# An audio tower on one core: the first token tile's row lists are turned and copied ahead of the second tile's picks

**Trace summary.** How to read it: one execution, slowest core, us unless ns; L and a number is a source line. 1 busy time by engine, 2 the same in 40 slices (tenths; PEclk the granted TensorE clock), 3 DMA queues, 4 the chain that set the end, 5 groups by cost and what they waited for, 6 DMA issues and landing times.

```text
span 3864.9 us, 61530 instructions
## 1 busy us (share of the span) xinstructions
PE 3114.9 (81%) x20324; PEld 1878.1 (49%) x20324; DVE 2672.6 (69%) x12887; ACT 1369.0 (35%) x3570; POOL 2730.6 (71%) x2852
## 2 busy tenths in 40 slices
PE   7377888888888888888788888888888888887844
PEld 4134445454545545464554536455454645545533
DVE  4767757786877768686776768677676867767322
ACT  2123234333424333343434334343433434343413
POOL 0177677777777777777777777777777777777770
PEclk9689889898999989999998999989999989998855
DMA  3023233232323323242332324232232423223320
GB/s 87 13 60 102 69 82 95 61 111 60 109 70 91 88 69 104 61 118 61 93 85 74 105 54 119 60 95 84 75 104 54 118 60 97 74 74 97 107 54 9
DMA packets 139974, 309.16 MB, mean 80 GB/s; under 512 B 54700, under 2 KB 56748, under 8 KB 139270
## 3 DMA queue, kind: packets, MB, share of 16 engines
q0 software_dynamic: 91136, 186.83, 18.5%
q1 hardware_dynamic: 48518, 118.40, 9.9%
HBM read 304.04 MB, written 0.99 MB: 79 GB/s over the span
## 4 chain that ended last, share of the span: by engine, by line
POOL 60%; issue 20%; PE 9%; DVE 9%; ACT 2%; DMA 0%; SPq 0%; POOLq 0%; DVEq 0%; ACTq 0%
POOL rowbuf L1203 60%; PE psum L435 2%; DVE lw L637 1%; DVE kvn L643 1%; PE psum L1230 1%; DVE cr L896 0%; PE psum L1536 0%; DVE lw L839 0%; DVE i L835 0%; DVE qT L1269 0%; PE psum L1162 0%; DVE i L849 0%; DVE kT L1269 0%; PE psum L482 0%; PE psum L1507 0%
## 5 line engine op out<-in xcount | busy, mean ns | idle before, releaser
L1203 POOL DMA_INDIRECT rowbuf<-table,idxT x2848 | 2730.4, 959 | 1050.1 <-issue 866.4
L435 PE MATMUL psum<-half_sb 128*128 128x484 f16 x2494 | 672.5, 391 | 33.4 <-ACT pr L1033 25.0
L1526 PE MATMUL psum<-ranks,half_sb 128*128 128x512 f16 x512 | 204.4, 399 | 239.1 <-DVE qT L1269 117.0
L435 PEld LDWEIGHTS psum<-half_sb 128*128 128x128 f16 x2494 | 227.0, 102 | 318.0 <-issue 123.9
L1269 DVE SCALAR_TENSOR_TENSOR qT<-psum,actT 128x512 f32<-128x512 f32 x256 | 174.3, 681 | 196.0 <-ACT actT L1045 195.7
L1536 PE MATMUL psum<-qT,ring 128*128 128x242 f32 x1024 | 266.6, 385 | 0.0
L1536 PE MATMUL psum<-kT,ring 128*128 128x242 f32 x1024 | 262.0, 379 | 0.0
L1526 PEld LDWEIGHTS psum<-ranks,half_sb 128*128 128x128 f16 x512 | 49.5, 97 | 422.4 <-DVE qT L1269 241.2
L1045 ACT ACTIVATE sm<-psum 128x512 f32<-128x512 f32 x256 | 153.5, 600 | 265.1 <-PE psum L1522 265.1
L1230 PE MATMUL psum<-rowbuf,wmain 128*32 128x128 f32 x4608 | 187.6, 313 | 57.7 <-DMA rowbuf<-table,idxT 57.7
L1521 PE MATMUL psum<-score_hi,half_sb 128*128 128x512 f16 x512 | 201.2, 393 | 30.4 <-ACT actT L1045 29.8
(11 more groups left out here) (388 smaller groups left out, 6387.8 us busy)
## 6 DMA issues: line engine op xcount, KB each, us to landing
ring<-blocks SPq DMA_DIRECT2D x256, 384.0 KB
rowbuf<-table,idxT POOLq DMA_INDIRECT x2848
xwin<-x SPq DMA_DIRECT2D x32, 272.2 KB
xT_sb<-xT SPq DMA_DIRECT2D x32, 62.5 KB
const_sb<-const SPq DMA_DIRECT2D x1, 1227.0 KB
half_sb<-half SPq DMA_DIRECT2D x1, 1182.0 KB, 23.3
rowbuf<-lattice SPq DMA_DIRECT2D x1, 1024.0 KB, 15.7
out<-h SPq DMA_DIRECT2D x16, 60.5 KB
```

Source lines behind the costliest of these rows:

```text
L435: nc.tensor.matmul(ps[bank][:, 0:DENSE * T], half_of("sel"), half_of("sel", 0, DENSE * T), start=True, stop=True)
L1203: pool.indirect_dma_start(rowbuf[:, n % SLOTS, i], None, table, bass.IndirectOffsetOnAxis(ap=idxT[b % 2][:, at:at + 1], axis=0))\
L1526: nc.tensor.matmul(ps[5][:, 0:COLS], half_of("sel", 128 * j), ranks[:], start=True, stop=True)\
```

**Timings so far.**

- time, median of 3 runs: 3876.56 us (3870.14 to 3880.91)
- the profiled execution: 3866.71 us, its span 3864.9 us
- TensorE matmul busy: 3114.9 us (81%)
- VectorE busy: 2672.6 us (69%)
- ScalarE busy: 1369.0 us (35%)
- GpSimd busy: 2730.6 us (71%), of which the 2848 indirect DMAs 2730.4 us, 959 ns each
- chain that ended last: POOL 60%, issue 20%, PE 9%, DVE 9%, ACT 2%
- granted TensorE clock, mean: 0.897 of full speed

**Computes.**

```python
# L2_ffn: per token and head the 16 best of 64 x 64 product keys
scores, idx = top_k(sim, 16)                       # for both halves of the key
index = idx[0][..., :, None] + 64 * idx[1][..., None, :]
score = scores[0][..., :, None] + scores[1][..., None, :]
final_scores, pk_idx = top_k(score.reshape(..., 256), 16)
final_indices = take_along_axis(index, pk_idx)     # rows of keys_table and values_table
# their rows, weighted by softmax(final_scores), give k and v of an attention over the tokens
# L3_ffn: of each batch's tokens only the CAP = 120 with the largest router weight get the network's output
weights = x @ wr + br
_, idx = top_k(weights, 121); sel_idx = idx[:, :120]
processed = zeros_like(x).at[sel_idx].set(y * w_sel);  out = processed + x
```

**Modification.** For every batch behind the first, the first tile's lists are turned between the dense tiles 17 and 18, into PSUM bank 5, and copied to `idxT` in two pieces; VectorE waits for the turned lists ahead of the second tile's picks, and TensorE waits for the copies ahead of its next work. Behind the dense tiles only the second tile's lists are turned and copied. Besides, the key words of the second selection are put together in one pass less (the low bits of the score now lie at the bottom of the word), and the count in `cap_vector` uses accumulating instructions in place of a product and two reductions.

```diff
@@ front_vector
                 nc.vector.tensor_copy(idxf[:, t], idxF[:]).then_inc(s_pk_idx, 1)
+                if b and t == 0:
+                    dve.wait_ge(s_pk_idxT, seen(s_pk_idxT))
+                    nc.vector.tensor_copy(idxT[b % 2][PICKS:128, P - CHUNK:FETCHES], ps[5][PICKS:128, P:T])
+                    nc.vector.tensor_copy(idxT[b % 2][:, 0:P - CHUNK], ps[5][:, CHUNK:P]).then_inc(s_idx_ready, 1)
...
             if b:
-                dve.wait_ge(s_pk_idxT, seen(s_pk_idxT, 2))
-                nc.vector.tensor_copy(idxT[b % 2][:], ps[2][:, CHUNK:T]).then_inc(s_idx_ready, 2)
+                dve.wait_ge(s_pk_idxT, seen(s_pk_idxT))
+                nc.vector.tensor_copy(idxT[b % 2][0:PICKS, P - CHUNK:FETCHES], ps[2][0:PICKS, P:T]).then_inc(s_idx_ready, 1)
@@ pick_vector
-            nc.vector.tensor_scalar(kbits[:, 1], bits, 127, 15, ALU.bitwise_and, ALU.logical_shift_left)\
-                .then_inc(s_dve, seen.one())
             own = ci[:, 0:GATHERED]
-            nc.vector.tensor_tensor(own, own, low, ALU.bitwise_or).then_inc(s_dve, seen.one())
+            nc.vector.scalar_tensor_tensor(own, own, 7, low, ALU.logical_shift_left, ALU.bitwise_or).then_inc(s_dve, seen.one())
...
-            nc.vector.tensor_tensor(kbits[:, 1], kbits[:, 1], own, ALU.bitwise_or).then_inc(s_dve, seen.one())
+            nc.vector.scalar_tensor_tensor(kbits[:, 1], bits, 127, own, ALU.bitwise_and, ALU.bitwise_or).then_inc(s_dve, seen.one())
@@ cap_vector
-            nc.vector.tensor_tensor(b_sm[:, 1], b_sm[:, 0], own, ALU.mult).then_inc(s_dve, seen.one())
-            dve.wait_ge(s_dve, seen.steps)
-            nc.vector.tensor_reduce(cnt[:, t:t + 1], b_sm[:, 1], AX.X, ALU.add).then_inc(s_dve, seen.one())
+            nc.vector.scalar_tensor_tensor(b_sm[:, 1], b_sm[:, 0], 1.0, own, ALU.mult, ALU.mult, accum_out=cnt[:, t:t + 1])\
+                .then_inc(s_dve, seen.one())
...
-            nc.vector.scalar_tensor_tensor(b_sm[:, 1], b_sm[:, 0], cnt[:, t:t + 1], b_sm[:, 1], ALU.is_gt, ALU.add)\
-                .then_inc(s_dve, seen.one())
-            dve.wait_ge(s_dve, seen.steps)
-            nc.vector.tensor_reduce(cnt[:, 2 + t:3 + t], b_sm[:, 1], AX.X, ALU.add).then_inc(s_dve, seen.one())
+            nc.vector.scalar_tensor_tensor(b_sm[:, 1], b_sm[:, 0], cnt[:, t:t + 1], b_sm[:, 1], ALU.is_gt, ALU.add,
+                                           accum_out=cnt[:, 2 + t:3 + t]).then_inc(s_dve, seen.one())
@@ heads_tensor
                 dense_tensor(pe, seen, b + 1, range(8 * n, 8 * n + 2))
+                if n == 2 and seen.picks:
+                    early_tensor(pe, seen, b + 2)
...
+        def early_tensor(pe, seen, b):
+            pe.wait_ge(s_pk_idx, seen(s_pk_idx))
+            pe.wait_ge(s_d_masked, (b - 1) * TILES + 18)
+            ends_tensor(ps[5], idxf[:, 0], pads[0])
+            nc.tensor.transpose(ps[5][0:PICKS, tile(0)], idxf[:, 0], K("ident")[:, 0:P]).then_inc(s_pk_idxT, 1)
+            pe.wait_ge(s_idx_ready, 2 * b + 1)
@@ turned_tensor
-            for t in range(2):
+            for t in range(1 if b else 0, 2):
```

More of the change, by code:

```diff
@@ L100, in __init__ @@
         self.work, self.units, self.place = [], 0, 0
+        self.picks = False
         self.heads, self.dense, self.back, self.of, self.items, self.points = False, False, False, 0, 0, 0
@@ L119, in turn @@
         self.work, self.units, self.place, self.end = carried + main + last, 0, 0, k >= B
+        self.picks = 1 <= k < B
         self.heads, self.dense, self.items, self.points = 2 <= k < B + 2, 1 <= k <= B, 0, 0
@@ L941, in pick_vector @@
             upper, lower = best[:, 0].bitcast(u32), best[:, 1].bitcast(u32)
-            nc.vector.tensor_scalar(idxF[:].rearrange("p (h k) -> p h k", h=GATHERED), lower, ROWS_BITS - 1, None, ALU.bitwise_and)\
+            nc.vector.tensor_scalar(idxF[:].rearrange("p (h k) -> p h k", h=GATHERED), lower, 7, ROWS_BITS - 1,
+                                    ALU.logical_shift_right, ALU.bitwise_and)\
                 .then_inc(s_dve, seen.one())
-            nc.vector.tensor_scalar(sbits[:], lower, 15, 127, ALU.logical_shift_right, ALU.bitwise_and)\
+            nc.vector.tensor_scalar(sbits[:], lower, 127, None, ALU.bitwise_and)\
                 .then_inc(s_dve, seen.one())
@@ L1925 @@
         "own": tiles((i == j) * 1.0), "high_key": np.broadcast_to(np.tile(place, GATHERED).view(np.float32), (P, GATHERED * n_cand)),
-        "low_key": np.broadcast_to(np.bitwise_or.outer(np.arange(GATHERED, dtype=np.uint32) * NKV, place).reshape(-1).view(np.float32),
+        "low_key": np.broadcast_to(np.bitwise_or.outer(np.arange(GATHERED, dtype=np.uint32) * NKV << 7, place).reshape(-1).view(np.float32),
                                    (P, GATHERED * n_cand)), "cos": cos, "sin": sin,
```

**Predicted.** The prediction took GpSimd's row fetches to bound the kernel, 224.4 us a batch. Its sum was 3876.6 - 13.5 (waits) - 1.6 (counts at the end), about 3861.5 us; it predicted 3862 us, range 3852 to 3873.

**Effect.** Run time stayed within half a per cent, down by 0.4%.

| | before | changed |
|---|---|---|
| time, median of 6 runs | 3875.80 us (3870.14 to 3881.11) | 3859.09 us (3855.88 to 3859.82) |
| ratio of the runs | | 0.996, 95% interval 0.9947 to 0.9972 |
| the profiled execution | 3866.71 us | 3859.25 us, span 3857.5 us |
| GpSimd's fetches, busy, in that profile | 2730.4 us | 2735.5 us |
| last fetch starts, in that profile | 3780.01 us | 3773.42 us |

What follows compares the result with a forecast made beforehand.

Steps and rivals of the forecast that it cites:

- GpSimd bounds the kernel and both of its waits for lists go: GpSimd's row fetches, 224.4 us a batch against lists every 221.9: its waits of 12.6 and about 3.1 us vanish.
- The lead is limited to about 15 us by the room in the row buffer, which costs some 2 us: Row buffer: two free places hold 40 us of fetches, so GpSimd leads the lists by about 15 us; 2 us taken off.
- The turn grows by 0.5 to 2 us: Each turn: VectorE's wait of 1.5 us and two copies, less about 1.5 us given back; covered by 2.5 us of slack.
- the feared one of 226 us: Dense tiles: the handshake stalls them, turns grow 4 us to 226, 21 us lost against 15 won, 3883 us; slower 0.06.
- Behind the last sum 1.5 to 1.8 us go: Last batch's counts at the end: four reductions or products of 0.41 us go, less a little, saving 1.5 to 1.8 us.
- 15.7 us of waits, taken from the median of 3876.6: GpSimd's two waits for lists, together 15.7 us in the profile, counted as gain (13.5 us in the sum) off 3876.6 us.
- the forecast of 15: Whole kernel: the gain expected, 13.5 us from GpSimd's waits and 1.6 us at the end, off 3876.6 us.
- a shorter turn: In each turn, one integer pass less per tile and the count's reductions give back about 1.5 us.

**Why the time came out 16.7 us lower, and what the prediction had right and wrong.**

**The main cause.** GpSimd issues all 2848 row fetches one behind the other and sets the end. The gain is in the main its lead: with the first token tile's lists in hand it no longer stands still between batch 0 and batch 1. In the kernel before that wait was 12.6 us in one profile (15.7 with a second small one) and 22.7 us in another; in the changed kernel GpSimd went on at once and lost 3.8 us later, for room in the row buffer. With all of the change in place and only GpSimd's start held back until both tiles' lists were there, the kernel took 3878.54 us, 0.21% over the kernel before as timed beside it (3870.32 us; interval 0.12 to 0.30%), with a wait of 21.1 us at that place. The early hand-over alone gained 0.13% and, timed again on another chip, 0.28%; the fused passes alone gained nothing measurable (3877.03 us, ratio 1.0009, 0.9997 to 1.0021). On a chip where all three were timed side by side the kernel before took 3873.77, the early hand-over alone 3864.28 and the whole change 3858.80 us: 9.5 of 15.0 us are the hand-over's, and 5.5 come from the fused passes once the lead is there.

**"GpSimd bounds the kernel and both of its waits for lists go": right.** Of 15.7 us nothing is left but two ordinary pauses of 0.3 us.

**"The lead is limited to about 15 us by the room in the row buffer, which costs some 2 us": right in kind, low in size in one profile.** GpSimd reached batch 1 at 392.1 and stood for 3.75 us behind 32 fetches, until the next turn's first sum freed a place; the full lists came at 412.7. Taken off, the lead is 412.7 - 392.1 - 3.75 = 16.9 us. A second profile of the changed kernel waited 2.2 us there.

**"The turn grows by 0.5 to 2 us": the term was mis-sized, and harmless as forecast.** The second pick grew from 43.6 to about 45 to 47 us a turn: VectorE waits 0.9 us and copies for 0.5 us, and TensorE stands 1.3 and 0.6 us (between 805 and 813 us of the trace; in the kernel before it stood there for 1.7 us, for another wait on VectorE). But the rest of the turn became shorter in some of the turns before GpSimd's pace takes over. In the one with the largest difference the stretch between the lists of one batch and the picks of the next is 112 us long in the kernel before and 105 in the changed one (length, busy time and instructions of each engine, granted clock, DMA share, GB/s), before:

```profile
862.00:974.00 112.00, 99.70 (x620) 50.41 (x618) 73.78 (x218) 36.98 (x90) 84.88 (x90) 0.90 0.22 59
```

and changed, with a granted clock of 0.98 where it was 0.90, that is, more of the stretch at 2.4 and less at 1.2 GHz (that the change itself raised the clock is not shown: from one batch's lists to the next batch's first pick it is 176.4 us in the kernel before and 169.5 here, but also 169.5 once in the kernel with the fused passes alone):

```profile
864.00:969.00 105.00, 91.57 (x622) 47.70 (x622) 72.68 (x223) 37.18 (x90) 80.01 (x83) 0.98 0.22 59
```

Over five turns the lists came every 221.3 us ((1738.1 - 631.7) / 5) against 221.9 before, so the turn did not grow, and the feared one of 226 us, in which the hand-over stalls the dense tiles, did not come. From turn 13 on the lists come 225.3 us apart in the changed kernel, at GpSimd's own pace (178 fetches 1.26 us apart): TensorE waits for landed rows there, 9.0 us in two turns, and the hand-over does not show in the time.

**"Behind the last sum 1.5 to 1.8 us go": wrong in size; it is 0.8.** From the start of the last fetch to the end of the span it is 84.9 us in the kernel before and 84.1 in the changed one (84.7 in a second profile of it). The two counts fell from 4.68 us (3857.09 to 3861.77) to 2.95 (3850.51 to 3853.46), as forecast; but then VectorE waits for TensorE's last product (L1737), which had been hidden behind them:

```profile
3853.34 0.08 DVE L1433 DVE_READ_ACCUMULATOR outT<-outT,const_sb 121x1 f32 x1
3853.46 0.16 DVE L1411 SCALAR_TENSOR_TENSOR const_sb<-const_sb 121x2 f32<-121x2 f32 x1
3854.41 0.29 DVE L1414 TENSOR_TENSOR v<-psum,rows_sb 121x128 f32<-121x128 f32 x1 [0.79 <-PE psum L1737]
```

**"15.7 us of waits, taken from the median of 3876.6": the step that failed without showing.** The 15.7 us belong to an execution of 3866.7 us. The median lies between that one and the second profile, 3879.1 us, with 22.7 us of waits and 5.0 us more of fetching. Against the first profile the change is worth 7.5 us, against the second 19.8, and the forecast of 15 fell between them by taking the small wait off the large time. The lengthening of fetches wasn't forecast: in the first pair it ate 5.1 us. So the time came within 2.4 us of the forecast 3861.5 in part by luck: the wait was taken too small for the median, the counts' gain too large, and the longer fetches and the fused passes' gain beside the lead were not in the sum at all. (The sum also took off 13.5 us where 15.7 less 2 is 13.7.)

**The fused passes** were put down as 1.5 to 1.8 us at the end and a shorter turn. On one chip the changed kernel was 5.5 us faster than the same with the old key words and counts (3858.80 and 3864.28 us). In those two profiles the fetches were 5.8 us shorter in sum, and 1.6 us less were waited for room, while the first list came 2.8 us later. Without the lead the same passes gained nothing. The shorter fetches stand beside the key words (7.1 us over the usual 0.944 us each for 13.7) and not beside the counts, but such sums vary between executions of one kernel, and no run changed the one without the other, so that part of the cause stays argued.

**What to carry to other kernels.**

Where one engine issues without a pause and sets the end, look for the few places at which it stands still, and count how far it could run ahead before the next buffer fills: here 32 fetches, 41 us, bounded the lead at 17 us. Work added to the other engines then costs little as long as their turn stays under the issuing engine's, but it is not free: it moves their passes against the fetches, which took 2730 us in sum in one of these profiles and 2741 in another. And before a wait read from one profile is subtracted from a median, compare that execution's own time with the median: the same wait was 15.7 us in one execution of this kernel and 22.7 in another. The scatter went down with it (3870 to 3881 us before, 3856 to 3860 after), though not by the wait alone: the early hand-over without the fused passes had no such wait in its profile and still ran from 3859 to 3873 us.

**What the runs showed of the hardware.**

The granted clock of one stretch of turn 1 (260 to 320 us), the same program both times, was 0.94 and 0.81, and the lists behind it came 10.1 us apart.

An indirect fetch of GpSimd, which takes 0.94 us as a rule here, took 1.34 and 1.67 us while VectorE built its one-hot tiles from two SBUF inputs (L1309, 512 columns). In the changed kernel, GpSimd:

```profile
645.14 1.01 POOL L1208 DMA_INDIRECT rowbuf<-table,idxT  x1 [0.30 <-issue]
646.45 1.34 POOL L1208 DMA_INDIRECT rowbuf<-table,idxT  x1 [0.30 <-issue]
648.10 1.67 POOL L1208 DMA_INDIRECT rowbuf<-table,idxT  x1 [0.30 <-issue]
```

and VectorE:

```profile
646.23 0.75 DVE L1309 SCALAR_TENSOR_TENSOR prT<-pr,const_sb 128x512 f16<-128x512 f16 x1
646.89 0.41 DVE L1306 TENSOR_SCALAR prT<-pr,const_sb 128x512 f16<-128x512 f16 x1
```

The Trainium skill, page "SBUF — State Buffer", section "SBUF: two separate sides", says that GpSimd and some VectorE instructions (those in a mode that uses both ports, or, against a GpSimd instruction that reads SBUF, those with two SBUF inputs) take turns on a shared port pair, the one that starts second being blocked until the first has ended. The longer fetches in this trace agree with that; a delay of 0.4 to 1.0 us is of the size of one or two such passes (0.41 and 0.75 us). That VectorE is blocked in turn is not seen here: all 128 passes of L1309 took 0.73 to 0.82 us. No run here separates the two kinds of instruction.
